# Local attention: TensorE's order of masks, scores and weight transposes

**Profiler page.** How to read it: one execution, slowest core, us unless ns; L and a number is a source line. 1 busy time by engine, 2 the same in 40 slices (tenths; PEclk the granted TensorE clock), 3 DMA queues, 4 the chain that set the end, 5 groups by cost and what they waited for, 6 DMA issues and landing times. The chain is left out here.

```text
span 3713.7 us, 79801 instructions
## 1 busy us (share of the span) xinstructions
PE 3072.8 (83%) x23892; PEld 2191.8 (59%) x23892; DVE 2689.8 (72%) x7216; ACT 2539.5 (68%) x5664; POOL 1308.4 (35%) x1671
## 2 busy tenths in 40 slices
PE   6659998787997387888886888888898888888888
PEld 3326667456887265666554566666654566666654
DVE  6866666755665766888787888888754888888766
ACT  6647776544665245777675888888754888888855
POOL 0012121574444112333233444444421444444433
PEclk8869998888999698999998999999999999999999
DMA  4123233332222544555422000000011000000021
GB/s 155 59 94 89 86 98 115 97 110 68 63 61 66 204 144 136 179 169 179 125 71 84 12 18 23 20 17 23 28 51 61 12 18 23 20 17 23 31 71 56
DMA packets 170819, 276.48 MB, mean 74 GB/s; under 512 B 26042, under 2 KB 100964, under 8 KB 169956
## 3 DMA queue, kind: packets, MB, share of 16 engines
q1 hardware_dynamic: 133876, 146.54, 13.1%
q0 software_dynamic: 36576, 117.92, 9.3%
q10 hardware_dynamic: 176, 9.58, 0.8%
HBM read 196.43 MB, written 87.11 MB: 76 GB/s over the span
## 5 line engine op out<-in xcount | busy, mean ns | idle before, releaser
L2257 POOL TENSOR_TENSOR window_P<-window_P,window_rec 128x512 f32<-128x512 f32 x256 | 265.8, 1039 | 565.4 <-DVE window_rec L2458 565.4
L2381 ACT ACTIVATE window_P<-window_pS,window_bias,window_rn 128x128 f32<-128x128 f32 x1024 | 371.6, 467 | 5.1 <-issue 2.1
L2265 POOL TENSOR_TENSOR window_rot<-window_A,window_B 128x512 f32<-128x512 f32 x256 | 325.9, 1273 | 131.8 <-DVE window_B L2444 131.8
L2318 PE MATMUL window_pS<-window_kTm,window_qT 128*128 128x256 f32 x1024 | 262.8, 379 | 0.0
L2454 DVE TENSOR_REDUCE window_total<-window_P 128x4 f32<-128x512 f32 x256 | 175.5, 686 | 109.2 <-ACT window_P L2381 109.2
L2411 ACT ACTIVATE window_PT<-window_pT 128x512 f32<-128x512 f32 x256 | 139.1, 596 | 166.5 <-PE window_pT L2328 166.5
L1750 DVE SCALAR_TENSOR_TENSOR moe_Hf<-moe_pU,moe_act_g 128x512 f32<-128x512 f32 x208 | 143.3, 689 | 141.7 <-PE moe_pU L1496 84.0
L1607 ACT ACTIVATE moe_act_g<-moe_pG 128x512 f32<-128x512 f32 x208 | 125.9, 605 | 155.6 <-PE moe_pG L1496 106.9
L2318 PEld LDWEIGHTS window_pS<-window_kTm,window_qT 128*128 128x128 f32 x1024 | 195.7, 191 | 34.9
L1428 POOL DMA_INDIRECT expert_rows<-moe_y,moe_xt x144 | 150.4, 1044 | 168.7 <-ACT moe_y L1562 130.3
L809 DVE TENSOR_REDUCE cross_top<-cross_pS 128x4 f32<-128x308 f32 x256 | 121.6, 476 | 115.8 <-PE cross_pS L623 108.5
(11 more groups left out here) (371 smaller groups left out, 9777.8 us busy)
## 6 DMA issues: line engine op xcount, KB each, us to landing
cross_bias<-in_bias POOLq DMA_DIRECT2D x62, 616.0 KB, 5.2
geglu_x<-tokens SPq DMA_DIRECT2D x48, 256.0 KB, 2.7
expert_slots<-in_empty_slots ACTq DMA_DIRECT2D x1, 9360.0 KB, 33.2
moe_xt<-expert_slots SPq DMA_DIRECT2D x36, 260.0 KB, 2.8
cross_x<-tokens SPq DMA_DIRECT2D x32, 256.0 KB, 3.0
cross_xr<-tokens SPq DMA_DIRECT2D x32, 256.0 KB, 3.1
moe_X<-expert_rows SPq DMA_DIRECT2D x16, 512.0 KB, 4.4
ffn_x<-tokens SPq DMA_DIRECT2D x32, 256.0 KB, 2.7
```

The lines of the kernel that those rows point to most:

```text
L2257: nc.gpsimd.tensor_tensor(P[i][:, h, :], P[i][:, h, :], rec[:, h].unsqueeze(2).to_broadcast([S, 4, S]), ALU.mult).then_inc(p_normed, 1)
L2265: nc.gpsimd.tensor_tensor(rot[j][i][:, :, :], A[j][:, :, :], Bm[j][:, :, :], ALU.add).then_inc(rot_done, 1)
L2318: last = nc.tensor.matmul(pS[j][:, 2 * c:2 * c + 2, :], qT[:, 2 * j + c, :], kTm[:, 2 * j + c, :, :], start=False, stop=(c == 1), skip_gro ...
L2381: nc.scalar.activation(P[i][:, h, :], pS[h // 4][:, h % 4, :], ACT.Exp, bias=bias[:, h:h + 1], scale=rn[i][:, h:h + 1]).then_inc(exp_done, 1)
```

**Timings so far.**

| | us |
|---|---|
| kernel before, median of 3 runs | 3721.69 (3717.34 to 3723.07) |
| the profiled execution | 3715.41 |
| its span | 3713.7 |
| busy in the span: PE | 3072.8 (83%) |
| busy: DVE | 2689.8 (72%) |
| busy: ACT | 2539.5 (68%) |
| busy: POOL | 1308.4 (35%) |

**Task.**

```python
qkv = shift_token(x) @ wqkv
q, k, v = heads(qkv)
q = l2norm(q) * qs
k = l2norm(k) * ksc
q, k = rotary_xpos(q, k)
# local_attention: windows of 64 that look one window back
sim = einsum('bhwid,bhwjd->bhwij', q * 8.0, k)
sim = where(mask, -finfo.max, sim)        # keys ahead, or over 64 back
attn = softmax(sim, axis=-1)
o = einsum('bhwij,bhwjd->bhwid', attn, v)
x = x + o @ wo
```

**Patch.** In each step PE writes both masks first, then the transposes of the first half of the weights of sequence s-4, then the scores of both halves, then the transposes of the second half. Before, it wrote the mask and the scores of half 0, the mask and the scores of half 1, and then all eight transposes. The wait for all three copies (`t_copied`) moves from ahead of the masks to ahead of the scores; the first half of the transposes waits for the first copy alone, that of the queries. The work itself is the same.

```diff
+            def turn_weights(s, b, j):
+                n = s - 4
+                if seq(s - 2):
+                    pe.wait_ge(t_copied, (s - 2) * 3 + 1 + 2 * j)
+                else:
+                    pe.wait_ge(pt_copied, n * 2)
+                pe.wait_ge(p_normed, n * 2 + j + 1)
+                for c in range(4):
+                    last = nc.tensor.transpose(pT[j][:, c, :], P[b % 2][:, 4 * j + c, :], ident[:, :])
+                last.then_inc(pt_ready, 1)
...
                 if seq(s - 2):
                     n = s - 2
-                    pe.wait_ge(t_copied, (n + 1) * 3)
                     for j in range(2):
                         if seq(n - 1):
                             pe.wait_ge(exp_done, (n - 1) * WH + 4 * j + 4)
                         nc.tensor.matmul(pS[j][:, :, :], identb[:, :], maskb[:, :].unsqueeze(1).to_broadcast([S, 4, S]),
                                          start=True, stop=False, skip_group_check=True)
+                if seq(s - 4):
+                    turn_weights(s, b, 0)
+                if seq(s - 2):
+                    pe.wait_ge(t_copied, (s - 1) * 3)
+                    for j in range(2):
                         for c in range(2):
                             last = nc.tensor.matmul(pS[j][:, 2 * c:2 * c + 2, :], qT[:, 2 * j + c, :], kTm[:, 2 * j + c, :, :],
                                                     start=False, stop=(c == 1), skip_group_check=True)
                         last.then_inc(s_ready, 1)
                 if seq(s - 4):
-                    n, i = s - 4, b % 2
-                    for h in range(WH):
-                        if h % 4 == 0 and not seq(s - 2):
-                            pe.wait_ge(pt_copied, n * 2)
-                        if h % 4 == 0:
-                            pe.wait_ge(p_normed, n * 2 + h // 4 + 1)
-                        last = nc.tensor.transpose(pT[h // 4][:, h % 4, :], P[i][:, h, :], ident[:, :])
-                        if h % 4 == 3:
-                            last.then_inc(pt_ready, 1)
+                    turn_weights(s, b, 1)
```

**Predicted.** A loop of hand-overs bound the 10.01 us step; afterwards PE would, at 8.95, taken as 9.1 with a hand-over left. Saving 0.9 us in 124 steps, 112 us, gives 3721.7 - 112 = 3610 us, range 3583 to 3655.

**After the run.** Change in run time: -3.0%.

| | before | after |
|---|---|---|
| median, us | 3719.52 (4 runs) | 3608.20 (4 runs, 3603.62 to 3609.47) |
| ratio after/before | | 0.9700, 95% interval 0.9683 to 0.9716 |
| the profiled execution / its span, us | 3715.41 / 3713.7 | 3603.62 / 3601.8 |
| step in the first local attention, us | 10.01 | 9.10 |

The kernel became 111 us faster; 0.91 us in each of the 124 full steps (62 in each of the two phases) would be 113 us. The engines' busy time is the same as before to within 20 us (PE 3091.5, ACT 2538.4, DVE 2673.5 us), so what went is waiting.

A forecast was written before the change was run, and what follows sets the result against it.

The forecast's parts named there:

- a loop of hand-overs: First local attention: PE waits for ACT's keys' copy, ACT for turned weights, PE for copied weights; 10.01 us a step.
- PE's idle time was free: Masks and first four transposes move into PE's wait for the keys, 0.83 us a step; nothing removed or added.
- PE becomes the bound: After the change PE limits the local-attention step, at 10.01 - 0.83 - 0.23 = 8.95 us.
- a hand-over for the second half of the weights: A hand-over left in the step after the change, taking the forecast from PE's 8.95 us to 9.1.
- ACT's own row: ACT alone could run a local-attention step in 10.01 - 1.34 = 8.67 us.
- the work that moves: Masks 0.39 and about 0.22 us, four transposes about half of 1.04; some 1.1 us, about PE's wait for keys.
- The rivals: Early transposes wait for GpSimd's weights or queries' copy, delaying scores 0.15 us a step: 3740 us; slower 0.03. DVE: 9.4 us.
- The upper end of the range: 3655 us, set by DVE, with 8.1 us of work, perhaps holding the step nearer 9.4 us.

**Why the prediction was right, and which step of it failed.**

**The time and the direction.** Forecast were 3610 us and a step of 9.1 us; measured 3608.20 us (ratio 0.9700, 0.9683 to 0.9716) and 9.10 us, against 3719.52 and 10.01 before.

**The main cause, as forecast: work left a loop of hand-overs.** The step of the kernel before is a closed loop: ACT copies the keys, PE writes masks and scores and turns four weight tiles, ACT copies the two halves of the weights, later runs the exponentials and copies the next keys. Its terms sum to 10.02 us. The new order takes two pieces out: the masks are written while ACT still copies the keys (masks and scores behind the copy 2.33 us, now 1.99), and ACT can copy the first half of the weights during the scores, so that the second half starts one copy, 0.50 us, earlier. Each piece alone gave its own part: with the masks alone ahead the kernel took 56 us less (0.43 us a step), with the first four transposes alone ahead 58 us less (0.49 us a step); together 114 us, and the whole change gave 111.

**PE's idle time was free, as forecast.** With both masks written a second time into PE's wait for the keys, the kernel before was not slower: 3714.82 us against 3722.38.

**The step that failed: "PE becomes the bound".** The prediction took PE's work without its waits, 8.95 us, as the new limit and added a hand-over for the second half of the weights, 0.15 us by estimate, which gave 9.1. PE's work in a step is indeed 8.92 us (9.35 measured with the masks written twice, less their 0.43), but it does not hold the step. With both masks left out of the kernel after, 0.43 us of PE work gone, the time stayed at 3611.30 us, and the loop keys' copy, scores, second transposes, second copy, exponentials, keys' copy closed in 9.10 us with them and without. So the loop that bound the kernel before still binds it, shortened by 0.92 us; PE stands 0.18 us behind it, which is why 0.43 us of further PE work cost only about 0.25 us a step. In every eighth step of the kernel after, ACT has 0.17 us more to do in that loop, and the step takes 9.28 us instead of 9.10; with the masks written twice, where PE's work does set the step, the same steps stay at 9.35 us. The loop's own terms would have given the step: 10.02 - 0.34 - 0.50 - 0.09 = 9.09 us. So would ACT's own row, which the prediction had at 8.67 us without its wait: the hand-over belonged to that sum, at 0.43 us, and 8.67 + 0.43 = 9.10. That 8.95 and a guessed 0.15 came to 9.1 as well was luck.

**Terms that were mis-sized.** The prediction put the work that moves at some 1.1 us; on the chain of waits the two masks and four transposes are 0.43 + 0.44 us of PE work, and what left the loop through them was 0.34 + 0.50. Another 0.09 came from a place that the prediction did not look at: PE starts the scores 0.04 us after the keys' copy, where the first mask started 0.13 us after it.

**The rivals.** The early transposes could have waited for GpSimd's scaled weights or for the queries' copy and delayed the scores. With them alone ahead, PE's weight loads stood idle for up to 0.8 us and then waited for the queries' copy (GpSimd's weights were ready 0.33 us or more before the transposes started), but in time in which PE would have waited for the keys; in the kernel after, the masks stand in front of them and no such wait is left in its rows from 2300 to 2600 us. DVE, busy 88% there, did not hold the step at 9.4 us. The upper end of the range does not follow from that step, either: 9.4 us would be 3646 us by the prediction's own sum, not 3655.

The Trainium skill, "Perfetto Trace Analysis", section "Optimization Strategy", advises to find the gaps on the engine in question and to let what they wait for start sooner. This case's traces agree for the kernel before: PE's gap of 0.83 us is gone and ACT's of 1.34 us is cut to 0.43. In the kernel after PE shows no gaps worth the name, yet it is not the bound.

**What to carry to other kernels.**

When engines hand tiles round a loop, write the loop as a sum and ask of every instruction on it whether it needs the hand-over ahead of it; the gain of moving one out is its term in the loop, not its length, and the terms of several moves add up until another row of work is as long. Compute the new step from that sum and from every engine's own work, and take the larger. A busy share of nearly 100% does not name the bound: take a little work away from that engine, or add a little, and see whether the time follows.

**What the runs showed of the hardware.**

**A PE row that is full without being the bound.** The profile page of the kernel after says of the chain that ended last:

```profile
PE 37%; ACT 3%; issue 3%; DVE 2%; POOL 1%; DMA 0%; POOLq 0%; ACTq 0%; DVEq 0%; SPq 0%
```

Before, PE had 19% and ACT 20%. With PE busy 99.8% in the windows, this reads as a kernel bound by PE. It hides 0.18 us of waiting in a step inside the scores (1.91 us on the chain; 1.73 when PE really had no wait), and leaving out 0.43 us of PE work moved nothing. In the rows around 2450 us the chain turns to ACT only in every eighth step, where PE's weight loads wait 0.34 us for the keys' copy; where they wait 0.15 to 0.16 us it stays on PE.

**The wait that ends last should be the one the instruction carries.** In the traces a wait stands either on the instruction itself or on another one ahead of it on the same engine. In the trace of the kernel before, the loop's steps have the wait for the keys' copy in a register instruction of 0.04 us ahead of the mask, and the mask's weight load carries the wait for the old exponentials, which had been met 2 us before. The mask started 0.12 to 0.13 us after the copy. With the two waits in the other order in the source, the weight load carried the wait for the copy and the mask started 0.05 us after it; the loop's steps fell from 10.01 to 9.94 us. In the steps written out around the loop it is the other way round. There the weight load carried the late wait before the swap (0.05 us, 9.94 us a step), and after it a semaphore instruction of 0.05 us did (0.14 us, 10.01 us a step). So the kernel fell only from 3719.09 to 3714.61 us (ratio 0.9986, 0.9977 to 0.9995), and what counts is the instruction that carries the wait in the program as built, which the order in the source alone does not tell. The Trainium skill, "Perfetto Trace Analysis", section "Identifying Dependency Chains", says that instructions that wait for several engines may have separate semaphore instructions put in front of them; the trace agrees in the steps written out, and puts about 0.09 us on it when the wait in front is the last to end.
